# A vision tower on eight cores: the last T5 norm as two centred terms, and output products in front of the last unit's transposes

**Trace summary.** The page is one execution under the profiler, slowest core; times in us unless marked ns, Lnnn a source line. Parts: engine busy times, 40 slices in busy tenths (PEclk is TensorE's granted clock), DMA queues, the critical chain, the costliest instruction groups (busy, mean ns, idle before and its releaser), DMA issues.

```text
span 278.2 us, 7436 instructions; the slowest of 8 cores (273.7 to 278.2 us)
## 1 busy us (share of the span) xinstructions
PE 261.6 (94%) x2778; PEld 225.3 (81%) x2778; DVE 105.6 (38%) x283; ACT 95.1 (34%) x299; POOL 59.7 (21%) x83
## 2 busy tenths in 40 slices
PE   7899999999989899999899999989999988998995
PEld 7887985799479799999848984889999975687874
DVE  2427227523751421220383338352310225732441
ACT  2234035522641413230364236333320431243430
POOL 7300004311421032320142114200511502000030
PEclk9999799999977999999999999999999999999999
DMA  5997989999620649989542664261860000000000
GB/s 151 263 299 183 213 231 285 316 351 312 202 88 14 245 103 215 271 195 313 184 170 88 220 208 172 85 173 33 199 226 2 0 1 2 2 2 0 2 4 14
DMA packets 26082, 42.00 MB, mean 151 GB/s; under 512 B 11872, under 2 KB 18208, under 8 KB 26048
## 3 DMA queue, kind: packets, MB, share of 16 engines
q1 hardware_dynamic: 25904, 41.34, 50.9%
q10 hardware_dynamic: 144, 0.20, 0.2%
HBM read 41.43 MB, written 0.10 MB: 149 GB/s over the span
## 4 chain that ended last, share of the span: by engine, by line
PE 83%; DVE 5%; issue 4%; DMA 2%; ACT 2%; POOL 1%; SPq 0%; POOLq 0%; DVEq 0%; ACTq 0%
PE bank L1216 80%; PE bank L1423 3%; DMA ring<-in_weights 2%; DVE big L989 1%; POOL big L568 1%; ACT qT L730 1%; DVE bias L1145 1%; ACT rstd L625 0%; DVE sm L1006 0%; DVE mx L997 0%; ACT rstd L627 0%; POOLq L144 0%; DVE xn L897 0%; DVE chosen L1192 0%; DVE big L1206 0%
## 5 line engine op out<-in xcount | busy, mean ns | idle before, releaser
L1216 PE MATMUL bank<-big,ring 128*128 128x130 f32 (+1 forms) x640 | 68.3, 285 | 0.4 <-DVE big L1206 0.3
L1216 PEld LDWEIGHTS bank<-big,ring 128*128 128x128 f32 (+1 forms) x640 | 61.9, 174 | 5.0 <-issue 3.0
L1216 PE MATMUL bank<-xn,ring 128*128 128x130 f32 (+1 forms) x384 | 35.2, 278 | 0.0
L1216 PEld LDWEIGHTS bank<-xn,ring 128*128 128x128 f32 (+1 forms) x384 | 33.4, 189 | 1.0
L1216 PE MATMUL bank<-mean_of 128*128 128x128 f32 x184 | 31.0, 311 | 1.6 <-DVE mean_half L859 1.6
L1216 PEld LDWEIGHTS bank<-mean_of 128*128 128x128 f32 x184 | 26.0, 213 | 5.8 <-issue 5.1
L594 POOL TENSOR_TENSOR big<-big 128x390 f32<-128x390 f32 x16 | 17.6, 1118 | 60.0 <-ACT big L784 31.5
L1216 PE MATMUL bank<-ug,ring 128*128 128x130 f32 (+1 forms) x288 | 28.4, 282 | 0.5 <-DVE ug L981 0.5
L1106 DVE TENSOR_TENSOR big<-big 128x390 f32<-128x390 f32 x16 | 12.1, 769 | 42.2 <-ACT big L784 35.4
L1216 PEld LDWEIGHTS bank<-ug,ring 128*128 128x128 f32 (+1 forms) x288 | 25.5, 189 | 2.7 <-issue 1.5
L784 ACT ACTIVATE big<-bank 128x390 f32<-128x390 f32 x32 | 13.7, 503 | 36.3 <-PE bank L1216 36.3
(11 more groups left out here) (193 smaller groups left out, 320.7 us busy)
## 6 DMA issues: line engine op xcount, KB each, us to landing
ring<-in_weights SPq DMA_DIRECT2D x55, 576.0 KB, 6.8
ring<-in_weights SPq DMA_DIRECT2D x16, 384.0 KB, 6.4
ring<-in_weights SPq DMA_DIRECT2D x1, 480.0 KB, 7.1
ring<-in_weights SPq DMA_DIRECT2D x1, 292.0 KB, 2.7
cst<-in_consts SPq DMA_DIRECT2D x1, 225.0 KB, 4.3
big<-in_patches ACTq DMA_DIRECT2D x1, 192.0 KB, 4.1
big<-in_patches SPq DMA_DIRECT2D x1, 192.0 KB, 3.9
ring<-in_weights SPq DMA_DIRECT2D x4, 48.0 KB, 5.5
```

The source lines that it names most:

```text
L1216: return pe.matmul(dst, lhs, rhs, start=start, stop=stop)
```

**Starting point.**

| what | value |
|---|---|
| time, median of 3 runs | 279.94 us (279.87 to 279.98) |
| profiled execution: its time, its span on the slowest core | 279.75 us, 278.2 us |
| spans of the 8 cores | 273.7 to 278.2 us |
| busy share of the span: PE, DVE, ACT, POOL | 94%, 38%, 34%, 21% |
| share of PE in the chain that ended last | 83% |

**Reference program.**

```python
def t5_layer_norm(x, w):
    var = jnp.mean(x * x, axis=-1, keepdims=True)
    return w * x * jax.lax.rsqrt(var + EPS)          # EPS = 1e-6, axis of 192
...
# _L0_ffn_ref: four T5 layers on 2 x 65 tokens of width 192, 12 heads of 64
for i in range(L):
    nx = t5_layer_norm(h, ln1[i])
    q, k, v = ...
    attn = jax.nn.softmax(scores, axis=-1)           # scores = q k + bias
    ctx = jnp.einsum('bhqk,bkhd->bqhd', attn, v).reshape(b, s, H * DK)
    h = h + ctx @ attn_o[i]
    nx = t5_layer_norm(h, ln2[i])
    y = jax.nn.relu(nx @ ffn_wi[i]) @ ffn_wo[i]      # layers 1 and 3: plus moe_ffn(nx)
    h = h + y
return t5_layer_norm(h, ln_f)
...
# the tower
h = h + _L0_ffn_ref(_layernorm(h), ...)
h = h + _L1_attn_ref(_layernorm(h), L1_attn_sc_token, L1_attn_W_qkv, L1_attn_W_proj, L1_attn_b_proj)
h = h + _L1_ffn_ref(_layernorm(h), ...)
```

**Change tried.** After the last layer, VectorE multiplies `uT` by the gain into `ug_next`; TensorE takes the mean of that before `rstd` is known; VectorE adds `(ug_next - mean) * rstd` to `xc`, which holds the centred `hT` of the layer norm before the T5 layers. GpSimd updates `hT` itself beside this. The products of the shared values go behind those of keys and queries, and their copy goes from VectorE to ScalarE. In each T5 layer the first half of `whole(0)` stands before the last unit's transposes, the first half of `whole(1)` before the last unit's contexts, and one `keep_warm` has two products for one.

```diff
@@ -351,7 +351,7 @@
         e_up, e_act = count("e_up", 2 * E), count("e_act", 2 * E)
         e_muld, e_mulp = count("e_muld", E), count("e_mulp", E)
         e_dn = count("e_dn", E - 1)
-        f_res = sem("f_res")
+        f_gu, f_res = sem("f_gu"), sem("f_res")
 
         b_sc = sem("b_sc")
         b_sca, b_scd = sem("b_sca"), sem("b_scd")
@@ -606,6 +606,13 @@
             pool.wait_ge(b_kd, 2)
             pool.tensor_scalar(kown[:, :, :, :], k_own, shift_row, None, ALU.add).then_inc(b_zero, 1)
 
+            pool.wait_ge(f_gu, 2)
+            wait(pool, n_rs, LAYERS, 1)
+            wait(pool, l_mean, 2, 1)
+            pool.tensor_tensor(ug_next[:, :, :], ug_next[:, :, :], over(rstd[:, :], 2), ALU.mult).then_inc(f_res, 1)
+            pool.wait_ge(f_res, 1)
+            pool.tensor_tensor(hT[:, :, :], hT[:, :, :], ug_next[:, :, :], ALU.add).then_inc(f_res, 1)
+
             pool.wait_ge(r_sqr, 1)
             pool.wait_ge(r_rs, 1)
             pool.tensor_tensor(r2[:, 0, 0:2, :], r2[:, 0, 0:2, :], over(rstd[:, :], 2), ALU.mult).then_inc(r_shared, 1)
@@ -795,6 +802,9 @@
                 act.activation(kall[:, g, N:KEYS], bank[:, g, 0:SC], ACT.Identity, bias=shift_row).then_inc(b_sca, 1)
             ln_block(2)
             act.wait_ge(b_zero, 1)
+            act.wait_ge(b_sc, 2)
+            act.activation(vsp[:, :, :, 0:DH], bank[0:SCH, 5, 0:2 * D].rearrange("p (j h d) -> p j h d", j=2, h=HEADS),
+                           ACT.Copy).then_inc(b_scd, 1)
             act.wait_ge(b_qkv, 3)
             act.activation(vp[:, :, :, 0:DH], bank[0:N, 5, 0:IMAGES * D].rearrange("p (i h d) -> p i h d", i=IMAGES, h=HEADS),
                            ACT.Copy).then_inc(b_va, 1)
@@ -1110,21 +1120,19 @@
                     wait(dve, (y_0, y_1)[c], OUTS[f"f{layer}"], 1)
                     residual(layer, 1, c, bank[:, 2 + c, 0:T])
 
+
+            for c in range(2):
+                wait(dve, n_u, LAYERS - 1, 3 + c)
+                dve.tensor_scalar(ug_next[:, c, :], uT[:, c, :], vecs("ln_f", c), None, ALU.mult).then_inc(f_gu, 1)
+            wait(dve, l_mean, 2, 1)
+            for c in range(2):
+                last = dve.tensor_tensor(xn[:, c, :], ug_next[:, c, :], bank[:, 6, 0:T], ALU.subtract)
+            step(last)
             wait(dve, n_rs, LAYERS, 1)
-            step(dve.tensor_tensor(xn[:, :, :], uT[:, :, :], over(rstd[:, :], 2), ALU.mult))
+            step(dve.tensor_tensor(xn[:, :, :], xn[:, :, :], over(rstd[:, :], 2), ALU.mult))
             for c in range(2):
-                dve.scalar_tensor_tensor(hT[:, c, :], xn[:, c, :], vecs("ln_f", c), hT[:, c, :], ALU.mult, ALU.add).then_inc(f_res, 1)
-
-
-            dve.wait_ge(b_zero, 1)
-            dve.wait_ge(f_res, 2)
-
-            def shared_values():
-                dve.wait_ge(b_sc, 2)
-                dve.tensor_copy(vsp[:, :, :, 0:DH], bank[0:SCH, 5, 0:2 * D].rearrange("p (j h d) -> p j h d", j=2, h=HEADS)
-                                ).then_inc(b_scd, 1)
-
-            ln_block(2, shared_values)
+                dve.tensor_tensor(xc[:, c, :], xc[:, c, :], xn[:, c, :], ALU.add).then_inc(l_xc.sem, 1)
+            wait(dve, l_rs, 2, 1)
 
 
             for g0, g1 in ((0, 1), (1, NG)):
@@ -1168,6 +1176,7 @@
                 dve.wait_ge(b_inv, k + 1)
                 dve.wait_ge(b_ys, k + 1)
                 dve.tensor_tensor(yT[:, g0:g1, :], ysum[:, g0:g1, :], binv[:, g0:g1, :], ALU.mult).then_inc(b_yd, 1)
+            dve.wait_ge(f_res, 2)
             for c in range(2):
                 wait(dve, (y_0, y_1)[c], OUTS["b"], 1)
                 dve.scalar_tensor_tensor(hT[:, c, :], bank[:, c, 0:T], vecs("b_proj", c), hT[:, c, :],
@@ -1501,7 +1510,7 @@
                 transposed(layer, 0)
                 values1(1)
 
-                keep_warm(1, 1)
+                keep_warm(2, 1)
                 transposed(layer, 1)
                 contexts(layer, 0)
                 wait(pe, p_add, layer, 4)
@@ -1509,8 +1518,6 @@
                 transposed(layer, 2)
                 contexts(layer, 1)
                 keep_warm(1, 3)
-                transposed(layer, 3)
-                contexts(layer, 2)
                 w, wc = loaded(pe, f"o{layer}"), loaded(pe, f"oc{layer}")
 
                 def both_ev(n):
@@ -1520,8 +1527,10 @@
 
                 both_ev(1)
                 whole(0, w, cT, 0, FH)
+                transposed(layer, 3)
+                contexts(layer, 2)
+                whole(1, wc, cT, 0, FH)
                 contexts(layer, 3)
-                whole(1, wc, cT, 0, FH)
                 both_ev(2)
                 whole(0, w, cT, FH, FH).then_inc(y_0.sem, 1)
                 whole(1, wc, cT, FH, FH).then_inc(y_1.sem, 1)
@@ -1621,6 +1630,8 @@
 
             wait(pe, n_sq, LAYERS, 2)
             moments(7, sq).then_inc(n_ms.sem, 1)
+            pe.wait_ge(f_gu, 2)
+            moments(6, ug_next).then_inc(l_mean.sem, 1)
 
 
             w = loaded(pe, "b_sc")
@@ -1639,12 +1650,10 @@
                 mm(dst, sc[:, 0:SC][:, s], wv[:, 0:D], True, False)
                 return mm(dst, sc[:, SC:2 * SC][:, s], wv[:, D:2 * D], False, True)
 
-            shared_values(0)
-            pe.wait_ge(f_res, 2)
-            ln_mean(2)
-            shared_values(1).then_inc(b_sc, 1)
             wait(pe, l_xc, 2, 2)
             keys_and_queries(4, wk, 6, loaded(pe, "b_q"), xc, 2, (b_qkv, b_qkv))
+            shared_values(0)
+            shared_values(1).then_inc(b_sc, 1)
 
             def rows_of(x):
 
```

**Effect.** The kernel now needs 1.1% more time.

The changed kernel takes 284.73 us (median of 12 executions) where the kernel before, timed beside it, takes 280.01 us (12 executions). The ratio is 1.0107, 95% interval 1.0063 to 1.0151; on 280.01 us that is 3.0 us more (1.8 to 4.2). Executions in which a die ran at a lower granted clock are left out of the ratio, but still stand in the medians.

The account below looks back on a forecast made before the run. Both stages were taken to be paced by TensorE and the two evictions it waits for. From 279.94 us, plus 4.0 us in the T5 layers, minus 0.2 us at the last norm, it forecast 283.7 us, between 282.0 and 284.8.

Parts of the forecast that it names:

- The eviction that nothing covers: In each T5 layer, TensorE waits about 0.65 us behind the last contexts for ScalarE's eviction of unit 3.
- The late start: The first output product, needing unit 1's eviction, starts 0.15, 0.39, -0.07 and 0.29 us later than the transposes did.
- the switch: In each T5 layer, one more long half product between small ones costs TensorE 0.17 us.
- The extra product of constants: In each T5 layer, the added product fits TensorE's wait for GpSimd and costs nothing.
- The last norm: After the last layer, the variance product comes 0.5 us earlier, shared-value products take back 0.3 us; gain 0.2 us.

**Why the prediction was right, and the steps in it that missed.**

**The main cause.** A unit is half of the heads of one image; a T5 layer has four, and ScalarE evicts the contexts of units 1 and 3. In each of the four T5 layers the new order leaves TensorE without work while ScalarE evicts unit 3. It also makes TensorE wait for unit 1, since the first output product, which reads it, now stands in front of the last transposes. On a core at full clock the matmul rows show waits of 0.70 and 0.27 us for these two evictions in every layer, 3.9 us in sum, and none in the kernel before. The stretch from the transposes of unit 2 to VectorE's first gain operation grew from 5.70, 5.49, 5.90 and 5.54 us to 6.67 us in every layer, 4.05 us in sum, and what lies between these stretches stayed the same to 0.01 us. With the layers' order changed alone, cores at full clock span 278.8 us; with the whole change 278.5; before 274.0.

**The eviction that nothing covers: right.** The prediction said that TensorE would wait about 0.65 us behind the last contexts, because the six product instructions that used to stand there (0.70 us) had moved forward. The matmul rows show 0.70 us. With the output product of chunk 0 put back, so that the last transposes go on time, the four layers still took 25.22 us where they took 22.63 before, and a core at full clock spanned 277.15 us, 3.1 us more than before.

**The late start and the switch: two terms mis-sized, and their errors cancel.** The prediction had the first output product start 0.15, 0.39, -0.07 and 0.29 us later than the transposes used to, with 0.10 us from the end of unit 1's eviction to the product. It added 0.17 us for one more group of long products between small ones. The layers lost 0.97, 1.18, 0.77 and 1.13 us, where it had said 0.97, 1.21, 0.75 and 1.11. But that closeness is in part luck. Measured from the transposes of unit 2, the loads of the product start 1.73 us on in every layer of the changed kernel, where those of the last transposes started 1.48, 1.22, 1.68 and 1.32 us on: later by 0.25, 0.51, 0.05 and 0.41 us, 1.22 in sum where 0.76 was forecast. The cause is that 0.21 us, not 0.10, pass from the end of the eviction (51.79 us) to the loads (52.00). From there to the gain operation a layer takes 4.94 us, where it took 4.22, 4.27, 4.22 and 4.22: 0.72 us more (0.67 in layer 1) and not 0.82, 2.83 in sum where 3.28 was forecast. The extra switch all but vanishes. The six instructions in front of the transposes cost 0.73 us, as their loads take 0.67 to those of the transposes and these 0.06 more than before; in a row six take 0.72 (2.15 us for 18).

A switch does cost time where such products stand in front of the small context products: six take 0.87 us to the next small one (53.15 to 54.02 in the kernel before), and twelve in a row 1.54 us (52.73 to 54.27 with both halves together), so a second separate group there costs 2 x 0.87 - 1.54 = 0.20 us. The Trainium skill, page "TensorEngine Tiling (Array Packing)", section "Key Properties", says that changing the tiling mode drains TensorE. The 0.20 us would fit that if the 65x64 products run in another mode than the full ones, but no run shows the mode or isolates the drain.

**The two costs do not add.** With the product of chunk 1 put back alone, a core at full clock gained 1.6 us (1.53 us of it in the layers) and not the 4 x 0.70 = 2.8 us of the wait for unit 3, since a gap of 0.53 us for VectorE's copy of the last transposes appeared in its place (the prediction made no claim on this; my expectation ahead of that run was 0.35). The old order covered both latencies: one half product stood behind the last transposes for the copy, the other behind the last contexts for the eviction.

**The extra product of constants: right, free.** It stands in a wait for GpSimd: in layer 0 of the changed kernel the gap behind it is 0.17 us, where it was 0.40 behind the single product, and the time from one layer's gain operation to the next layer's transposes of unit 2 is the same in both kernels (22.07 and 22.08 us between the first two).

**The last norm: mis-sized.** The prediction gave it 0.2 us, as the difference of 0.5 us won at the variance product and 0.3 us taken back by the shared-value products behind the queries. The first term was 0.64 us and the second 0.65: the scores start 9.38 us after the last residual, 9.37 before. The eight instructions need 1.22 us of loads. Only 0.65 us passed before from VectorE's first scaling of the keys to the scores (229.63 to 230.28), so only about half of them is hidden there, and that stretch is now 1.31 us (232.64 to 233.95); I had put the hidden part too high. With these products ahead of the keys, where TensorE waits anyway, the scores come 0.45 us earlier (one execution).

**The sum.** Forecast were 283.7 us from 279.94, a ratio of 1.013; measured were a ratio of 1.0107 (1.0063 to 1.0151) and a median of 284.73 us, close to the upper end of the range (282.0 to 284.8). Core 2 of the two profiled executions closes: it comes to the first of these stretches 0.40 us earlier in the changed kernel, which no edit of the change asks for, loses 4.05 us in the layers, and takes 54.03 us (224.57 to 278.6) instead of 53.89 (220.91 to 274.8) from the last residual to the end. Together that is the 3.8 us between its spans. The 0.14 us at the end can't be told from scatter: from the last gain operation of layer 3 on, the four other cores of the kernel before at a clock of 0.999 or more differ by 0.9 us among themselves (97.2 to 98.1). Of the 4.5 us between the medians of full-clock cores, 0.3 us stay open beside these; they are within the scatter of such cores (273.1 to 275.5 before).

**What to carry to other kernels.**

An eviction between two products of the same engine is a latency that needs work behind it; before moving a filler forward, ask which wait it was filling. A filler has two edges: it must be ready to start when its turn comes, and it must still be there when the last result is evicted. A latency that comes off one engine's path pays only if what stands next on that path doesn't grow by as much: move independent products into the waits, not behind them.

**What the hardware showed beyond this.**

Single cores fall to half clock for some microseconds and come back, in both kernels, and this sets the device time. Core 4 after, by stretches (columns as above; the last but two is the granted clock):

```profile
74.00:80.00 6.00, 5.56 (x58) 3.67 (x57) 4.48 (x12) 4.97 (x21) 3.83 (x5) 1.00 0.35 104
80.00:91.00 11.00, 10.03 (x64) 9.24 (x65) 2.11 (x7) 1.29 (x4) 0.44 (x1) 0.54 0.12 26
91.00:281.90 190.90, 178.98 (x1998) 154.90 (x1997) 66.31 (x183) 62.52 (x187) 39.66 (x45) 1.00 0.37 113
```

and two microseconds inside the middle one:

```profile
82.00:84.00 2.00, 2.00 (x21) 1.76 (x20) 0.86 (x2) 0.00 (x0) 0.00 (x0) 0.50 0.00 0
```

From about 81 to 91 us the granted clock is 0.50, the 1.2 GHz level, and before and behind it 1.00, the 2.4 GHz level. TensorE had been busy 5.56 of the 6 us before 80 us, with gaps of 0.4 to 0.6 us between weight loads around the transposes of layer 1. Core 2 of the same execution had nearly the same pattern (1.57 us busy in 78 to 80 on both cores) and kept full clock, so the rows don't tell why one falls. Core 5 of the kernel before fell at the same place, but for less long (0.62, 0.50, 0.50 and 0.67 in the four stretches of 2 us from 80 to 88), and once more near 30 us (0.82, 0.50 and 0.82 from 28 to 34). Both this core and core 4 after have a mean clock of 0.982, by two falls and by one. Cores with a mean clock of 0.980 to 0.983 span 282.5 us (median of 24) where full-clock cores span 278.5; before, 278.4 (38) where they span 274.0. That is 4 us, as much as the whole change.

The falls are not equally common. In the 25 executions of the kernel before, 124 of 200 cores have a mean clock under 0.997; with only the last norm changed it is 44 of 80. With the new order in the layers it is 42 of 96, with that order alone 9 of 32, and with either half put back 36 and 27 of 80. So the slowest core of the kernel before carries more lost clock, and a ratio of device times shows less than the cores do: 3.0 of 4.5 us for the change, and none of the 3.1 us with chunk 0's half back, although its interval (0.995 to 1.0046) would have shown them. Whether it is the new waits that keep cores from falling is not shown.
